# Weight low halves moved from Pool to VectorE inside the routing, and zero rows written in two transfers

**Profiler page.** How to read it: one execution, slowest core, us unless ns; L and a number is a source line. 1 busy time by engine, 2 the same in 40 slices (tenths; PEclk the granted TensorE clock), 3 DMA queues, 4 the chain that set the end, 5 groups by cost and what they waited for, 6 DMA issues and landing times.

```text
span 232.6 us, 4654 instructions
## 1 busy us (share of the span) xinstructions
PE 191.3 (82%) x1349; PEld 165.1 (71%) x1350; DVE 152.9 (66%) x597; ACT 101.4 (44%) x235; POOL 115.5 (50%) x149
## 2 busy tenths in 40 slices
PE   6699999999999999987972659898989899899100
PEld 6499867677889999976862548786868788687000
DVE  2677959589529685788877516675767767675135
ACT  2198876966311543221013015564646556465000
POOL 4452222232311877868777931565665656566500
PEclk9999999999999999999996758999999999999855
DMA  6998889899739773801011021232332222220088
GB/s 232 372 395 289 323 306 364 335 330 256 82 114 330 212 246 112 251 26 34 24 49 46 23 69 36 72 90 70 87 83 61 78 64 75 59 64 0 0 288 253
DMA packets 29172, 36.04 MB, mean 155 GB/s; under 512 B 3400, under 2 KB 26066, under 8 KB 27108
## 3 DMA queue, kind: packets, MB, share of 16 engines
q1 hardware_dynamic: 26336, 31.53, 43.4%
q0 software_dynamic: 2528, 4.24, 5.6%
q10 hardware_dynamic: 292, 0.07, 0.2%
HBM read 29.42 MB, written 7.39 MB: 158 GB/s over the span
## 4 chain that ended last, share of the span: by engine, by line
PE 69%; DMA 9%; DVE 7%; ACT 5%; POOL 4%; issue 3%; SPq 1%; POOLq 0%
PE two_banks L645 12%; PE two_banks L606 11%; PE bank L801 9%; PE bank L614 5%; PE bank L790 5%; PE two_banks L823 5%; PE two_banks L821 5%; PE two_banks L822 5%; POOL x_sorted L521 3%; PE bank L645 3%; ACT adjT L850 3%; DMA adjT<-y_tokens 3%; DMA x_mid<-in_x 3%; PE two_banks L807 2%; DMA x_sorted<-a_rows,slot 2%
## 5 line engine op out<-in xcount | busy, mean ns | idle before, releaser
L553 POOL DMA_INDIRECT y_tokens<-a_rows,y_dest x47 | 45.6, 971 | 37.2 <-issue 21.4
L521 POOL DMA_INDIRECT x_sorted<-a_rows,slot x32 | 34.7, 1083 | 14.4 <-issue 7.6
L645 PE MATMUL two_banks<-scaled,adjT 128*128 128x128 f32 x320 | 40.3, 279 | 0.0
L645 PEld LDWEIGHTS two_banks<-scaled,adjT 128*128 128x128 f32 x320 | 37.4, 192 | 0.0
L850 ACT COPY adjT<-two_banks 128x1024 f32<-128x1024 f32 x32 | 31.0, 1019 | 9.2 <-PE two_banks L606 9.1
L606 PEld LDWEIGHTS two_banks<-ident,a_rows 128*128 128x128 f32 x256 | 29.9, 146 | 6.5 <-issue 6.4
L606 PE MATMUL two_banks<-ident,a_rows 128*128 128x128 f32 x256 | 32.5, 282 | 1.9 <-ACT adjT L850 1.9
L1180 DVE TENSOR_TENSOR a_rows<-a_rows,two_banks 128x256 f32<-128x256 f32 x47 | 19.8, 421 | 20.4 <-ACT a_rows L912 20.4
L801 PE MATMUL bank<-w_raw,a_rows 128*128 x188 | 29.1, 277 | 0.1
L912 ACT ACTIVATE a_rows<-two_banks 128x256 f32<-128x256 f32 x47 | 18.0, 383 | 22.2 <-PE two_banks L823 22.2
L952 DVE TENSOR_REDUCE row_sum<-a_rows 128x1 f32<-128x2048 f32 x12 | 27.4, 2281 | 0.0
(11 more groups left out here) (134 smaller groups left out, 307.8 us busy)
## 6 DMA issues: line engine op xcount, KB each, us to landing
a_rows<-in_adj SPq DMA_DIRECT2D x16, 1024.0 KB, 5.6
a_rows<-x_sorted SPq DMA_DIRECT2D x47, 65.0 KB, 1.8
w_raw<-in_L_ffn_w SPq DMA_DIRECT2D x6, 384.0 KB, 6.4
w_raw<-in_L_ffn_w SPq DMA_DIRECT2D x2, 768.0 KB, 6.3
adjT<-y_tokens SPq DMA_DIRECT2D x3, 512.0 KB, 5.2
x_sorted<-pad SPq DMA_DIRECT2D x17, 65.0 KB, 5.8
x_mid<-in_x SPq DMA_DIRECT2D x4, 256.0 KB, 6.0
w_raw<-in_L_ffn_w SPq DMA_DIRECT2D x2, 512.0 KB
```

Source lines behind the costliest of these rows:

```text
L521: nc.gpsimd.indirect_dma_start(x_sorted, bass.IndirectOffsetOnAxis(ap=slot[:, u, k, t:t + 1], axis=0), rows[:, u, t, k, :], None).then_inc ...
L553: nc.gpsimd.indirect_dma_start(y_tokens, bass.IndirectOffsetOnAxis(ap=y_dest[:, u, :].bitcast(U32), axis=0), y_out[:, u, :], None, bounds_ ...
L645: mm = nc.tensor.matmul(acc_bank(g)[:, t * D:(t + 1) * D], blocks[:, first + t, j, :], scaled[:, j, :], start=j == 0, stop=j == NT - 1)
```

**Starting point.**

| what | value |
|---|---|
| median of 3 executions | 237.38 us (233.66 to 238.42) |
| the profiled execution | 234.31 us, its span 232.6 us |
| TensorE, VectorE, Pool, ScalarE busy | 82%, 66%, 50%, 44% |
| adjacency tiles, from issue to landing | 5.6 us (median of 16) |
| the 17 transfers of null rows, 65 KB each | issued by SyncE from 50.3 to 60.0 us, 5.8 us to landing |
| low half on VectorE, 10 times | 678 ns each, from 93.4 us |
| low half on Pool, 6 times | 1275 ns each: one at 98.5 us, two at 107.5 us, three at 132.3 us |
| `chosen` (line 1057) of group 4, at 98.05 us | 1.82 us |
| indirect send of 128 rows by Pool, 32 times | 958 ns median, 3730 ns at most |

**Task.**

```python
def reference(x, adj, W, b, gate_w, gate_b, w1, w2, w3):
    xn = layernorm(x)
    a = adj + eye(2048)
    d = a.sum(axis=1) ** -0.5                     # 0 where infinite
    x = x + (d[:, None] * a * d[None, :]) @ (xn @ W.T + b)
    xn = layernorm(x)
    probs = softmax(xn @ gate_w + gate_b)         # 16 experts
    top_probs, top_idx = top_k(probs, 2)          # then scaled to sum to 1
    h = silu(xn @ w1[e]) * (xn @ w2[e])           # hidden 256
    return x + sum(top_prob[e] * (h @ w3[e]) for e in the two chosen)
```

**Modification.** Pool takes no low half any more. VectorE takes all 16 inside the loop over the groups: two more after group 3's rows are filled, two after its slots are known, four (not two) in each of groups 4 and 5, and four (not one) in group 6. The five that it took behind the table are gone from there. The 17 transfers of null rows by SyncE, behind the last adjacency tile, become two, issued by ScalarE in the middle of the first stage, after the copies of row tile 8: one of 16 times 128 rows, and one of 128 rows.

```diff
-        POOL_LOW = (0, 1, 2, E - 3, E - 2, E - 1)
-        DVE_LOW = [e for e in range(E) if e not in POOL_LOW]
-
-        def take_low(eng, tensor_tensor, e, done):
-            eng.wait_ge(high_ready, e + 1)
+        def take_low(dve, e):
+            dve.wait_ge(high_ready, e + 1)
             low = slice(e * WROW + LOW, e * WROW + LOW + BANK)
             high = slice(e * WROW + HIGH, e * WROW + HIGH + BANK)
-            tensor_tensor(w_parts[:, low], w_raw[:, low], w_parts[:, high].bitcast(F32), ALU.subtract).then_inc(done, 1)
+            nc.vector.tensor_tensor(w_parts[:, low], w_raw[:, low], w_parts[:, high].bitcast(F32),
+                                    ALU.subtract).then_inc(low_ready, 1)
...
-            sp.wait_ge(consts, NCONST)
-            for e in range(E + 1):
-                sp.dma_start(x_sorted[e * REGION:e * REGION + P, :], pad[:]).then_inc(pads_sent, 16)
...
-            sp.wait_ge(pads_sent, 16 * (E + 1))
+            sp.wait_ge(pads_sent, 16 * 2)
...
-            pool_low = iter(POOL_LOW)
             for g in range(3, 6):
                 send_rows(g, 0, 1)
                 group_root(g + 1)
                 send_rows(g, 1, 4)
-                for e in islice(pool_low, (1, 2, 0)[g - 3]):
-                    take_low(pool, nc.gpsimd.tensor_tensor, e, low_pool)
...
             send_rows(8, 0, 2)
-            for e in pool_low:
-                take_low(pool, nc.gpsimd.tensor_tensor, e, low_pool)
...
-                        pe.wait_ge(low_dve, len(DVE_LOW))
-                        pe.wait_ge(low_pool, len(POOL_LOW))
+                        pe.wait_ge(low_ready, E)
...
                 copy_rows(k)
+                if k == NT // 2:
+                    act.wait_ge(consts, NCONST - 1)
+                    act.dma_start(x_sorted[0:NULL_ROW, :].rearrange("(e r) n -> r e n", r=REGION)[0:P],
+                                  pad[:].unsqueeze(1).to_broadcast([P, E, ROW])).then_inc(pads_sent, 16)
+                    act.dma_start(x_sorted[NULL_ROW:NULL_ROW + P, :], pad[:]).then_inc(pads_sent, 16)
...
+            low_parts(2)
             choose(3)
             place(3)
+            low_parts(2)
             for g in range(4, NG - 3):
                 mix(g)
                 low_parts(1)
                 fill_rows(g)
-                low_parts(1)
+                low_parts(2)
                 choose(g)
                 place(g)
+                low_parts(1)
             mix(NG - 3)
             low_parts(1)
             fill_rows(NG - 3)
+            low_parts(3)
...
             nc.vector.tensor_copy(table[:], bank[7][0:1, 0:2 * NTP]).then_inc(table_ready, 1)
-            low_parts(len(DVE_LOW))
```

More of the change, by code:

```diff
@@ L269, in graph_moe @@
         high_ready = sem("high_ready")
-        low_dve = sem("low_dve")
-        low_pool = sem("low_pool")
+        low_ready = sem("low_ready")
         xgT_high = sem("xgT_high")
@@ L1093, in _ @@
             dve.wait_ge(scaled_ready, NPAIR)
-            dve_low = iter(DVE_LOW)
+            lows = iter(range(E))
             def low_parts(n):
-                for e in islice(dve_low, n):
-                    take_low(dve, nc.vector.tensor_tensor, e, low_dve)
+                for e in islice(lows, n):
+                    take_low(dve, e)
             mix(0)
```

**Estimate beforehand.** Routing was taken as bound by a chain of waits through VectorE and Pool. Terms: 0.4 - 2.8 + 1.0 = -1.4 us; as the median before lay high in its spread, 235.0 us was forecast, range 231.5 to 238.5.

**Outcome.** The kernel now needs 3.6% more time.

The kernel became slower: 242.62 us (median of 4 executions, 240.5 to 243.38) against 235.53 us before (median of 4, 233.66 to 238.42), 7.1 us more. The ratio of 1.0365, with a 95% interval of 1.0284 to 1.0447, is that of the fast executions alone, without the two slower ones before (237.38 and 238.42 us), and so it is larger than the 1.030 of the two medians. The forecast was 235.0 us. The profiled execution has a span of 241.6 us against 232.6 us.

What follows compares the result with a forecast made beforehand.

Steps and rivals of the forecast that it cites:

- ScalarE's two issues: First stage: issuing the null rows' two transfers falls into ScalarE's wait for the eager products, at no cost.
- the ways to the other side: First stage and group 6: small rows block loads 8 us, 5 reaching TensorE; sends 2 us later; near 241.5 us; slower over 2%: 0.10.
- Contention for the DMA engines: First stage: 1.1 MB of null rows among adjacency tiles, 3 us of transfer, mostly hidden, taken as 1 us.
- The routing: Groups' chain: VectorE gets 4.4 us back, takes eleven more low halves, 7.5 us, partly in waits; 0.4 us longer.
- The last send: Routing's end: last indirect send, on the path, falls from 3.73 us without VectorE's five low halves beside it; 2.77 us go.
- these two terms of the forecast: Routing and its end: 0.4 us longer for the chain of waits, 2.8 us less for the last indirect send.

**Why the prediction was wrong.**

**The main cause.** The kernel lost 7.1 us by the medians (9.0 us between the two profiled executions) because ScalarE's queue stood still in the first stage, where TensorE transposes the adjacency tiles and ScalarE copies them out of PSUM, the memory that TensorE writes to. ScalarE issued a transfer of 2048 null rows (zeros, 520 bytes each) and, right behind it, one of 128 rows. The second took 11.43 us to issue, and ScalarE's copies, which TensorE waits for, come behind it in the same instruction stream. With the two transfers issued in the other order and nothing else changed, both issues took 1.09 us together and the kernel took 235.03 instead of 242.62 us. With the null rows' transfers alone changed and the low halves of the weights left where they were, it took 244.69 us in one execution against 235.52 us.

**The step that failed.** The forecast said that ScalarE's two issues fall into time in which it waits anyway, for TensorE's eager products (the blocks of the adjacency product formed as the tiles come), and it put their cost at nothing. In the kernel before, SyncE's 17 issues of 128 rows each had taken 0.44 us in the median and 1.56 us at most. The first issue by ScalarE did cost 0.41 us; the second found 2048 rows ahead of it and took 11.43 us. That a queue can hold the engine that issues was not in the forecast at all, not even among the ways to the other side, and this is why its range up to 238.5 us missed.

**What the stall cost.** ScalarE stood 10.87 us. TensorE waited 9.64 us for its copy where it had waited 0.32 us, so 9.3 us. Behind the wait TensorE's own work was slower: the granted clock, 1.00 up to 46 us, fell during the standstill and was 0.50 from 48 to 56 us, the slower of the two levels (1.2 GHz against 2.4 GHz). The next 16 transposes took 3.65 us instead of 1.94 us, and the four eager products behind them 2.61 instead of 1.88 us; from the start of these transposes to the start of the next ones it was 5.88 us instead of 3.71 us, another 2.2 us. Together that is 11.5 us, by which the stage grew from there. With the two transfers in the other order TensorE had no such standstill, and the clock was 1.00 from 38 to 68 us. The Trainium skill, "TensorE: Matmul & The Clock Gate", Part 1, says that "the default state is throttled, and activity releases the throttle"; this trace agrees, with 0.50 behind the standstill and 1.00 from 58 us on.

**Contention for the DMA engines** between null rows and adjacency tiles was put at 1 us, and at 5 us in the named way to the other side. With the order turned, so that no queue stands still, the null rows among the adjacency tiles cost 1.8 us by the medians (235.03 us against 233.24 us with the low halves alone moved) and 4.0 us up to the first gate product in the profiled executions. The forecast had counted 3 us of transfer at the adjacency's own rate; the 2048 rows landed 14.9 us after their issue in the changed kernel and 19.7 us after it in the other order. The term was too small, and it was not the cause. That the unfavourable time named, 241.5 us, lay near the measured one was chance: it was to come from late tiles and late sends, and neither made it. That the kernel with the order turned took 235.03 us, the very time forecast, is in part chance too: the terms of the forecast add up to -1.4 us, the measured change is -0.5 us, and the forecast had in effect started from 236.4 us, where the kernel before measured 235.52 us.

**The routing** was put at 0.4 us longer and grew by 0.7 us, from the first gate product to the start of the last send. `chosen`, VectorE's comparison that marks the chosen experts, had taken 3.03 us beside two of Pool's low halves and 1.82 us beside one, and takes 0.22 to 0.23 us now. This paid for 4.4 us of the 7.5 us that VectorE's eleven additional low halves take; part of the rest falls into its waits. The mechanism was as described: `chosen` started 0.45 us ahead of Pool's two low halves and ended only after them. The Trainium skill, "SBUF — State Buffer", under "Who interferes with whom", states that a VectorE instruction with two SBUF inputs contends with a GpSimd instruction that reads SBUF, and this trace agrees in so far as the 3.03 us are gone once Pool takes no low half.

**The last send** was put at -2.8 us, and from its start to the first read 2.9 us went (5.37 to 2.51 us). This send, Pool's indirect transfer of the last 128 rows, is again 0.96 us instead of 3.73 us, with none of VectorE's low halves beside it. The cause forecast is supported by the other sends of the same kind: beside two low halves they took 1.31 to 1.60 us, beside three 2.19 us, and beside five it had been 3.73 us. With the low halves moved alone the kernel took 233.24 us against 235.52 us, a ratio of 0.9915 (0.9887 to 0.9943), near the -2.4 us of these two terms of the forecast.

**What stays open** is how much the queue takes. An issue went in with 128 and with 1024 rows ahead of it, and was held with 2048 ahead (11.43 us; behind two transfers of 1024 rows, 9.81 us). For rows of 520 bytes on ScalarE's queue the limit on what lies ahead is therefore between 1024 and 2048 rows. It is not one on the sum with the issue's own rows: 2048 behind 128 went in in 0.73 us, 128 behind 2048 did not. Whether it counts rows, bytes or pieces was not tried; nor was how much shorter the hold is when no adjacency tiles share the DMA engines, or a place for the null rows where these engines are idle.

**What to carry to other kernels.**

A transfer issued by an engine that also computes is not always free: here, behind 2048 rows of 520 bytes in the same queue, the next issue stood for about 10 us, and with it every instruction of that engine. Put such transfers on an engine that does not compute, at a place where nothing urgent is queued behind them, as with SyncE behind the last adjacency tile in the kernel before, or make the large one the last that the engine issues, and look in the trace at how long the issue took, not only at when it landed. Two changes in one step can hide each other: here a gain of about 2 us was covered by a loss of 9 us.

**What the runs showed of the hardware that was not expected.**

- The time to issue a transfer depends on what lies ahead of it in its queue: 128 rows took 0.36 us to issue with no other null rows in the queue and 9.81 to 11.43 us behind 2048 rows, while 2048 rows took 0.41 us and, behind 128, 0.73 us. In the changed kernel the held issue ended 3 us before the transfer ahead of it landed (at 51.1 us, the landing at 39.22 + 14.9 = 54.1 us), so it does not wait for that transfer's landing.
- An indirect send by Pool is stretched by VectorE's low halves: 0.96 us alone, 1.31 to 1.60, 2.19 and 3.73 us beside two, three and five of them; beside three and beside five it ended 0.8 us after the last of them.
